# Eleven groups of matmuls on constants in TensorE's queue between the stages of a four-layer attention and expert network

## The chip, the cores and the metric

The kernel runs on one core of a Trainium2 chip. The metric is the device time of one execution in microseconds (us), the median of several. An engine works through its own queue in order: TensorE (PE in the profile, PEld for its weight loads), VectorE (DVE), ScalarE (ACT), GpSimd (POOL) and SyncE (SP, which starts DMAs). The engines wait for one another by semaphores alone. TensorE's clock has two levels, 2.4 GHz and 1.2 GHz; the profile shows the granted share, 1.00 or 0.50.

## What is computed

Sixteen sequences of 64 tokens (1024 rows of 128) pass through four layers. Each layer normalizes, attends to a context, adds, normalizes again, applies a feed-forward part and adds. Layer 0: 16-head causal attention, then dense experts. Layer 1: attention with rotated queries and keys, then 16 gated experts. Layer 2: one-head attention, then a mixture-of-experts attention with its own norms. Layer 3: masked attention, then experts that each choose 32 tokens.

```python
def layernorm(x): return (x - mean(x)) / sqrt(var(x) + 1e-5)
x = x + L0_xattn(layernorm(x), ctx);  x = x + L0_ffn(layernorm(x))
x = x + L1_xattn(layernorm(x), ctx);  x = x + L1_ffn(layernorm(x))   # top-4 of 16 experts
x = x + L2_xattn(layernorm(x), ctx);  x = x + L2_ffn(layernorm(x))   # moe attention, 8 head pairs
x = x + L3_xattn(ctx, layernorm(x), mask); x = x + L3_ffn(layernorm(x))
```

## The kernel before

Everything stays on the chip. The residual X lies with 128 tokens on the partitions, eight tiles of them; a half p is four tiles. Each engine's program is written out by hand, so its order is that of the code. PSUM has three slots of two banks, given to jobs in a fixed plan (`psum_plan`), and a fourth (ACC) for sums. `take(pe, name)` (L472) lets TensorE wait until the earlier job in the slot has been read; `wait_full` and `wait_read` wait for a job's matmuls or for its readers.

Between two stages stands a norm. DVE adds the last result to X, takes statistics (`stats_of`, L986), POOL takes the power -0.5 (L618), DVE scales into XN (`scale`, L997) and raises `xn_ready[p]`. TensorE's `rows_to_columns(n, p)` (L1518) takes slot `x.n.p`, waits for `xn_ready[p]` and transposes four tiles (L1525); ACT copies them to XT (L762 or L764), and the next matmuls read XT. While DVE and POOL work on the norm, TensorE has nothing to do.

The places that matter here, in order of the program:

- `s1.0`, the first scores of layer 1's attention (L1566 to L1583). They wait for the rotated queries (`q_ready`, from DVE L1096, L1106, L1109). Slot `s1.0` held `v1.0`, four reads by DVE at L1084.
- `x.3.0` and `x.3.1`, the columns for layer 1's experts. Behind them the routing matmuls (L1746) and the expert matmuls in three parts (L1536 to L1538, 128x512); DVE's `hidden` (L1243) multiplies their results.
- `x.4.0` and `x.4.1`, the columns for layer 2's attention: a mask matmul (L1772) and scores (L1775), a softmax, transposes (L1783), products (L1792).
- `x.5.0` and `x.5.1`, the columns for layer 2's gates (L1532), whose sigmoids are ACT L893.
- `x.6.0` and `x.6.1`, the columns for layer 2's last feed-forward (L1941, then L1947). Slot `x.6.1` held `v3.0`, the values of layer 3, which DVE reads at L1084 in the same stretch. L1941 goes into the slot that held `v3.1`, the last four of DVE's eight reads at L1084.
- `x.7.0`, the first half of layer 3's queries (L1629), then its scores (mask L1574, L1579), which DVE reduces at L1054.
- `x.8.0` and `x.8.1`, the columns for layer 3's router (L1963) and experts (L1536 to L1538 again, read by ACT L964).

Of the kernel before, what the change touches and what calls it, by code (L numbers as in the profile page):

```python
# [74 lines left out]
QKV = 256 + 1024  # L75
L3W = 3 * 16 * 128
L1_AT = 2 * L2W
L1_LAG = 4
TIE = 1e-37
L3_LAG = 3  # L80
# [176 lines left out]
def build(nc, io):  # L257
# [4 lines left out]
    with ExitStack() as ctx:  # L262
# [33 lines left out]
        sel = sb("sel_sb", [96, NSEL, P], BF16)  # L296
# [190 lines left out]
        def take(pe, name):  # L487

            if read_before[name]:
                pe.wait_ge(slot_read[slot_of[name]], read_before[name])  # L490
            return slot(name)
# [1022 lines left out]
        def _(pe):  # L1514
            def done(ins, name):
                ins.then_inc(full(name), 1)

            def rows_to_columns(n, p):  # L1518

                l = COLUMNS_OF[n]  # L1520
                name = f"x.{n}.{p}"
                s = take(pe, name)
                pe.wait_ge(xn_ready[p], l + 1)
                for t in range(4):
                    ins = pe.transpose(s[:, 128 * t:128 * t + 128], XN[LN_ROWS[l]][:, 4 * p + t, :], ident)  # L1525
                done(ins, name)
# [38 lines left out]
            def attention(i, q, wait_q, mask, v, then=()):  # L1565
                for t in range(T + 3):  # L1566
                    if t < T:
                        name = f"s{i}.{t}"
                        wait_q(t // 4)
                        pe.wait_ge(kx_ready, 8 * ATT[i] + t + 1)  # L1570
                        s = take(pe, name)
                        if mask is not None:
                            for n in range(2):
                                pe.matmul(half(s, n), identb, over(mask(t), 8), start=True, stop=True)  # L1574
                        for bb in range(2):
                            tok = 128 * t + 64 * bb
                            for n in range(2):
                                rows_n = slice(64 * n, 64 * n + 64)
                                ins = pe.matmul(half(s, n)[64 * bb:64 * bb + 64, :], q[rows_n, tok:tok + 64],  # L1579
                                                KX8[t % 2][rows_n, bb, :, :],  # L1580
                                                start=mask is None, stop=True, skip_group_check=True)
                                if bb == 1:
                                    done(ins, name)  # L1583
                    if t in then:
                        then[t]()
                    if 1 <= t <= T:
                        u = t - 1
                        name = f"p{i}.{u}"
                        pe.wait_ge(at_exp, 8 * ATT[i] + u + 1 + 2 * (i == 3))
                        s = take(pe, name)  # L1590
                        for hp in range(HP):
                            c = slice(128 * hp, 128 * hp + 128)
                            ins = pe.transpose(s[:, c], PB[:, u % 3, c], ident)  # L1593
                            if hp % 4 == 3:
                                done(ins, name)
                    if 2 <= t < T + 2:
                        u = t - 2
                        if u == 0:
                            v[1]()
                        wait_read(pe, f"p{i}.{u}", 2)  # L1600
                        if u >= 2:
                            pe.wait_ge(at_out, 8 * ATT[i] + u - 1)
                        for bb in range(2):
                            for hp in range(HP):
                                r, at = 32 * (hp % 4), 128 * (hp // 4) + 64 * bb
                                ins = pe.matmul(OT_acc[u % 2][r:r + 18, at:at + 64],
                                                VX[v[0]][:, 2 * u + bb, hp, :, :].rearrange("p j d -> p (j d)"),
                                                PT[u % 2][:, 128 * hp + 64 * bb:128 * hp + 64 * bb + 64],
                                                start=True, stop=True)
                        ins.then_inc(ot_full, 1)  # L1610
                    if t >= 3:
                        u = t - 3
                        pe.wait_ge(ot_read, 8 * ATT[i] + u + 1)
                        for g in range(2):
                            c = slice(128 * g, 128 * g + 128)
                            ins = pe.transpose(OR_acc[u % 2][:, c], OT[u % 2][:, c], ident)
                        ins.then_inc(acc_full, 1)
                    if i != 0 and t == 7:
                        turned_outputs(i, 0)
                    if i != 0 and t == 8:  # L1620
                        project_outputs(i, 0)
# [106 lines left out]

            rows_to_columns(2, 0)
            pe.wait_ge(ld_wb, 16)  # L1730
            project_values(1, weight("wv1"), [0])
            columns_there(2, 0)
            both = (("q1a", "wq1"), ("q1b", "wq1p"))
# [365 lines left out]
```

## Time and profile before

| what | value |
|---|---|
| median of 3 runs | 702.7 us (702.32 to 703.13) |
| the profiled execution, its own time | 702.55 us |
| its span, first to last instruction | 700.7 us |
| PE busy | 592.6 us, 85% of the span |
| DVE, ACT, POOL busy | 485.2, 231.0, 318.2 us |
| mean granted TensorE clock | 0.941 |

The clock is low in some slices of the first third and again behind 530 us. The middle, some 240 us of layer 2's expert attention, has the full clock throughout. An idle time in a row stands in brackets, with what ended it; a row of several instructions gives the time from the first's start to the last's end. A matmul's own time includes its way through the array, so the distance from start to start is what a queue of them costs.

### The profile page before, as it was taken

To read this page: it belongs to the slowest core of one execution; us is meant where nothing else is said; L and a number is where in the kernel's file an instruction comes from. 1 tells how busy PE (TensorE), PEld (TensorE's weight loads), DVE (VectorE), ACT (ScalarE), POOL (GpSimd) and SP (SyncE) were. 2 spreads that over 40 slices of the span, in tenths; PEclk is the share of its full clock that TensorE was granted. 3 is DMA by queue.
4 is the path that set the end of the run, shared out by engine and by line. 5 is a ranking of instruction groups with operands and counts; after the bars stand their busy time and mean duration, and the time that the engine had idled before them with its cause. 6 is when DMAs were issued, how large, how long until landed. Compare 5 with 4: busy or idle time off the path is not lost. (4 is left out here: it accounts for less than half of the span.)

```text
span 700.7 us, 12782 instructions
## 1 busy us (share of the span) xinstructions
PE 592.6 (85%) x5205; PEld 470.0 (67%) x5205; DVE 485.2 (69%) x821; ACT 231.0 (33%) x417; POOL 318.2 (45%) x286
## 2 busy tenths in 40 slices
PE   4696868779955987999999999999897588688996
PEld 1255735567853565988888888888894334556885
DVE  3887279766556768678778888878662766576664
ACT  0265426543323433213040403030204057253550
POOL 6332225000024288869696978778406257100000
PEclk9899989969987999899999999999999799799999
DMA  9900060000000109949595967777712000008301
GB/s 281 316 2 2 1 236 2 1 1 1 1 0 0 31 31 213 238 101 257 110 250 109 230 165 175 175 176 176 175 70 112 0 1 2 1 4 330 121 31 30
DMA packets 25993, 72.89 MB, mean 104 GB/s; under 512 B 5632, under 2 KB 11504, under 8 KB 25328
## 3 DMA queue, kind: packets, MB, share of 16 engines
q1 hardware_dynamic: 23248, 65.24, 35.5%
q10 hardware_dynamic: 2688, 6.84, 2.9%
q8 instruction: 41, 0.67, 0.4%
q14 instruction: 16, 0.13, 0.1%
HBM read 66.76 MB, written 1.11 MB: 97 GB/s over the span
## 5 line engine op out<-in xcount | busy, mean ns | idle before, releaser
L1671 PEld LDWEIGHTS psum<-stage,big 128*128 128x128 f32 x1280 | 152.8, 193 | 8.5 <-DVE big L1504 2.2
L1671 PE MATMUL psum<-stage,big 128*128 128x128 f32 x1280 | 155.4, 276 | 3.3 <-DVE big L1504 1.8
L618 POOL TENSOR_TENSOR rstd<-vareps,minus_half 128x4 f32<-128x4 f32 x22 | 22.3, 1014 | 176.1 <-DVE vareps L995 176.1
L692 POOL TENSOR_TENSOR big<-big 128x512 f32<-128x512 f32 x43 | 55.1, 1282 | 10.3 <-DVE big L1351 10.3
L1351 DVE TENSOR_TENSOR big<-psum,big 128x1024 f32<-128x1024 f32 x43 | 52.4, 1220 | 6.4 <-PE psum L1538 5.7
L1536 PE MATMUL psum<-KX_r,ctxR_sb_r 128*128 128x512 f32 x128 | 54.9, 429 | 0.0
L1538 PE MATMUL psum<-KX_r,PT_r 128*128 128x512 f32 x128 | 50.6, 395 | 0.0
L1537 PE MATMUL psum<-stage_r,PT_r 128*128 128x512 f32 x128 | 50.5, 394 | 0.0
L855 ACT ACTIVATE KX_r<-stage 128x1280 fp32r<-128x1280 f32 x8 | 10.2, 1273 | 105.0 <-DMA stage<-in_w_l 105.0
L906 ACT ACTIVATE PB<-PB,rsum 128x64 f32<-128x64 f32 x128 | 31.5, 334 | 40.4 <-DVE rsum L1343 40.4
L1536 PE MATMUL psum<-PT_r,stage_r 128*128 128x512 f32 x100 | 43.8, 438 | 0.0
L1525 PE MATMUL psum<-consts_sb,XN 128*128 128x128 f32 x72 | 16.3, 368 | 31.4 <-DVE XN L1001 25.4
L1593 PEld LDWEIGHTS psum<-consts_sb,PB 128*128 128x128 f32 x192 | 21.3, 144 | 31.0 <-ACT PB L787 30.8
L1054 DVE TENSOR_REDUCE mx<-psum 128x16 f32<-128x1024 f32 x24 | 29.3, 1223 | 18.1 <-PE psum L1579 18.0
L632 POOL TENSOR_TENSOR KX<-KT,headcol 128x1024 f32<-128x1024 f32 x16 | 31.5, 1973 | 18.7 <-PE psum L1579 17.5
L1593 PE MATMUL psum<-consts_sb,PB 128*128 128x128 f32 x192 | 27.1, 286 | 13.1 <-ACT PB L787 12.5
L787 ACT ACTIVATE PB<-PB 128x1024 f32<-128x1024 f32 x24 | 25.4, 1057 | 37.5 <-DVE PB L1055 37.5
L1525 PEld LDWEIGHTS psum<-consts_sb,XN 128*128 128x128 f32 x72 | 10.8, 185 | 37.6 <-issue 31.2
L686 POOL TENSOR_TENSOR QT<-QT,stage 128x1024 f32<-128x1024 f32 x8 | 18.9, 2369 | 34.0 <-DMA stage<-XT 31.5
L762 ACT ACTIVATE XT<-psum 128x512 f32<-128x512 f32 x14 | 8.3, 596 | 76.5 <-PE psum L1525 76.5
L693 POOL TENSOR_TENSOR big<-big 128x256 f32<-128x256 f32 x43 | 31.5, 732 | 3.4
L1364 DVE TENSOR_TENSOR big<-psum,VX 128x1024 f32<-128x1024 f32 x16 | 19.6, 1224 | 17.7 <-PE psum L1671 17.7
(275 smaller groups left out, 1376.0 us busy)
## 6 DMA issues: line engine op xcount, KB each, us to landing
stage<-in_w_l SPq DMA_DIRECT2D x16, 512.0 KB, 7.0
gate_ring<-kept_outputs SPq DMA_DIRECT2D x32, 256.0 KB, 8.5
VX<-kept_outputs SPq DMA_DIRECT2D x32, 256.0 KB, 4.9
stage<-in_w_l ACTq DMA_DIRECT2D x1, 4224.0 KB, 28.6
OC<-kept_outputs SPq DMA_DIRECT2D x16, 256.0 KB, 9.9
XT<-kept_outputs SPq DMA_DIRECT2D x16, 256.0 KB, 8.2
small<-kept_outputs SPq DMA_DIRECT2D x16, 256.0 KB, 7.6
PB<-kept_outputs SPq DMA_DIRECT2D x16, 256.0 KB, 6.1
```

Source lines behind the costliest of these rows:

```text
L632: pool.tensor_tensor(KX8[t % 2], over(src, HP, 2), over(over(headcol[:, :], S, 2), 2, 1), ALU.mult)\
L692: settle(pool.tensor_tensor(yb[:, :, 0:4, :], yb[:, :, 0:4, :], yb[:, :, 4:8, :], ALU.add))
L693: settle(pool.tensor_tensor(yb[:, :, 0:2, :], yb[:, :, 0:2, :], yb[:, :, 2:4, :], ALU.add))
L906: ins = act.activation(pb, pb, ACT.Copy, scale=rsum2[:, hp % 2, g:g + 1])
L1054: settle(dve.tensor_reduce(m, sc, AX.X, ALU.max))
L1351: dve.tensor_tensor(YG[n % 3].rearrange("p (g v) -> p g v", v=64), slot(name).rearrange("p (g v) -> p g v", v=64), over(GV[:, t, 16 * hp:1 ...
L1525: ins = pe.transpose(s[:, 128 * t:128 * t + 128], XN[LN_ROWS[l]][:, 4 * p + t, :], ident)
L1536: pe.matmul(out, w[1], x[0], start=True, stop=True, skip_group_check=True)
L1537: pe.matmul(out, w[0], x[1], start=False, stop=True, skip_group_check=True)
L1538: return pe.matmul(out, w[0], x[0], start=False, stop=True, skip_group_check=True)
L1593: ins = pe.transpose(s[:, c], PB[:, u % 3, c], ident)
L1671: ins = pe.matmul(ACC[:, 128 * t:128 * t + 128], x[:, 128 * t:128 * t + 128], w, start=first and t % 4 == 0, stop=True, skip_group_check=True)
```

## The change

Before the wait of eleven places TensorE gets matmuls that read nothing but `sel`, a bf16 table of zeros and ones that is loaded at the start. They write the slot that the next job overwrites, so that their results are never read. Their number is fixed: 20 before `s1.0`, 6 and 4 before `x.3.0` and `x.3.1`, 16 and 10 before `x.4.*`, 18 and 10 before `x.5.*`, 13 before `x.6.1`, 30 before `x.7.0`, 8 and 6 before `x.8.*`: 141 in all. Each is one 128x512 bf16 matmul. So that they can be placed, the slot is taken ahead of the waits for queries and keys in `attention`, and the wait for the load of `sel` moves to the front of layer 1.

```diff
+FILL = {(3, 0): 6, (3, 1): 4, (4, 0): 16, (4, 1): 10, (5, 0): 18, (5, 1): 10, (6, 1): 13, (7, 0): 30, (8, 0): 8, (8, 1): 6}
...
+            def keep_busy(s, n):
+
+                for _ in range(n):
+                    pe.matmul(s[:, 0:512], sel[:, 0, :], sel[:, 0:4, :].rearrange("p k n -> p (k n)"), start=True, stop=True,
+                              skip_group_check=True)
+
             def rows_to_columns(n, p):
 
                 l = COLUMNS_OF[n]
                 name = f"x.{n}.{p}"
                 s = take(pe, name)
+                keep_busy(s, FILL.get((n, p), 0))
                 pe.wait_ge(xn_ready[p], l + 1)
...
                         name = f"s{i}.{t}"
+                        s = take(pe, name)
+                        if i == 1 and t == 0:
+                            keep_busy(s, 20)
                         wait_q(t // 4)
                         pe.wait_ge(kx_ready, 8 * ATT[i] + t + 1)
-                        s = take(pe, name)
...
             rows_to_columns(2, 0)
             pe.wait_ge(ld_wb, 16)
+            pe.wait_ge(ld_sel, 16)
             project_values(1, weight("wv1"), [0])
```

On TensorE, at the start of layer 1's attention, before (L1736 the first queries, L1579 the scores, L1525 the transposes of `x.2.1`):

```order
L1736 MATMUL psum<-XT,wb_sb 128x512 [waits slot_read0,slot_read1]
L1736 MATMUL psum<-XT,wb_sb 128x512 [waits slot_read1]
L1579 MATMUL psum<-KX,QT 64x512 [waits slot_read2,kx_ready,q_ready]
L1579 MATMUL psum<-KX,QT 64x512 x3
L1525 MATMUL psum<-consts_sb,XN 128x128 [waits xn_ready1,slot_read0]
L1525 MATMUL psum<-consts_sb,XN 128x128 x3
```

The same place of TensorE in the change (later lines have moved down by 10 or so; L1522 is the new matmul):

```order
L1747 MATMUL psum<-XT,wb_sb 128x512 [waits slot_read0,slot_read1]
L1747 MATMUL psum<-XT,wb_sb 128x512 [waits slot_read1]
L1522 MATMUL psum<-sel_sb 128x512 [waits slot_read2]
L1522 MATMUL psum<-sel_sb 128x512 x19
L1589 MATMUL psum<-KX,QT 64x512 [waits kx_ready,q_ready]
L1589 MATMUL psum<-KX,QT 64x512 x3
```

The wait for the slot has gone from the scores to the first of the twenty; the scores keep the waits for keys and queries.

On TensorE, where layer 2's last feed-forward begins, before (L1525 the transposes of `x.6.0`, then of `x.6.1`):

```order
L1525 MATMUL psum<-consts_sb,XN 128x128 [waits xn_ready0,slot_read1]
L1525 MATMUL psum<-consts_sb,XN 128x128 x3
L1525 MATMUL psum<-consts_sb,XN 128x128 [waits xn_ready1,slot_read2]
L1525 MATMUL psum<-consts_sb,XN 128x128 x3
L1941 MATMUL psum<-XT,wb_sb 128x512 [waits slot_read0,slot_read1]
L1941 MATMUL psum<-XT,wb_sb 128x512
```

The same place of TensorE in the change:

```order
L1533 MATMUL psum<-consts_sb,XN 128x128 [waits xn_ready0,slot_read1]
L1533 MATMUL psum<-consts_sb,XN 128x128 x3
L1522 MATMUL psum<-sel_sb 128x512 [waits slot_read2]
L1522 MATMUL psum<-sel_sb 128x512 x12
L1533 MATMUL psum<-consts_sb,XN 128x128 [waits xn_ready1]
L1533 MATMUL psum<-consts_sb,XN 128x128 x3
L1952 MATMUL psum<-XT,wb_sb 128x512 [waits slot_read0,slot_read1]
```

The thirteen stand behind the wait for the slot that DVE's reads of `v3.0` free, and ahead of the transposes.

## Rows read from the trace of the kernel before

**Rows 1.** Stretches of the span: start:end, us; engines' busy us; then granted clock.

```profile
98.60:105.30 6.70, 6.01 (x20) 2.20 (x16) 3.37 (x4) 2.94 (x3) 1.90 (x1) 0.50 0.39 151
139.60:153.10 13.50, 9.83 (x36) 8.03 (x35) 8.22 (x31) 6.32 (x9) 1.98 (x2) 0.50 0.01 1
197.30:200.90 3.60, 0.00 (x0) 0.00 (x0) 2.93 (x15) 0.00 (x0) 1.01 (x1) 1.00 0.00 0
201.00:207.70 6.70, 4.09 (x17) 3.55 (x18) 2.36 (x13) 2.45 (x3) 1.01 (x1) 0.50 0.00 0
218.10:228.20 10.10, 6.08 (x13) 3.27 (x14) 5.28 (x20) 4.19 (x6) 3.96 (x3) 0.50 0.00 0
532.10:535.40 3.30, 3.15 (x4) 1.51 (x5) 0.00 (x1) 0.69 (x1) 3.22 (x2) 0.50 0.00 0
552.60:562.70 10.10, 6.04 (x17) 1.68 (x17) 5.92 (x27) 1.28 (x2) 4.40 (x3) 0.50 0.00 0
603.80:613.90 10.10, 8.02 (x30) 6.50 (x29) 5.01 (x19) 2.77 (x5) 1.01 (x1) 0.50 0.01 2
```

**Rows 2.** Instructions in order of time, TensorE, 238 us: start, us, what.

```profile
238.21 1.89 PE L1873 MATMUL psum<-VX,beaten 112*128 112x512 bf16 x8 [0.64 <-DVE VX L1373]
```

**Rows 3.** The same, TensorE, 146 us.

```profile
146.22 1.09 PE L1525 MATMUL psum<-consts_sb,XN 128*128 128x128 f32 x4 [0.64 <-DVE XN L1001]
```

**Rows 4.** The same, TensorE, 91 to 105 us.

```profile
91.14 1.98 PE L1736 MATMUL psum<-XT,wb_sb 128*128 128x512 f32 x4
98.00 1.51 PE L1579 MATMUL psum<-KX,QT 64*64 64x512 f32 x8 [4.87 <-DVE QT L1109]
...
101.24 3.78 PE L1629 MATMUL psum<-XT,wb_sb 128*128 128x512 f32 x4 [0.69 <-ACT XT L762]
```

**Rows 5.** The same, DVE, 92 us.

```profile
91.96 1.78 DVE L1084 TENSOR_TENSOR VX<-psum,rows_sb 64x256 f32<-64x256 f32 x4
```

**Rows 6.** The same, DVE, 154 us.

```profile
154.44 1.22 DVE L1243 TENSOR_TENSOR KX<-QT,psum 128x1024 f32<-128x1024 f32 x1 [0.91 <-PE psum L1538]
```

**Rows 7.** The same, TensorE, 206 to 224 us.

```profile
206.00 1.90 PE L1775 MATMUL psum<-ctxT_sb,XT 128*128 128x128 f32 x8
...
207.96 1.05 PE L1775 MATMUL psum<-ctxT_sb,XT 128*128 128x128 f32 x8
...
219.58 1.09 PE L1525 MATMUL psum<-consts_sb,XN 128*128 128x128 f32 x4 [4.33 <-DVE XN L1001]
223.21 1.09 PE L1525 MATMUL psum<-consts_sb,XN 128*128 128x128 f32 x4 [2.55 <-DVE XN L1001]
```

**Rows 8.** The same, ACT, 228 us.

```profile
227.75 1.02 ACT L893 ACTIVATE big<-psum 128x1024 f32<-128x1024 f32 x1 [0.85 <-PE psum L1532]
```

**Rows 9.** The same, TensorE, 530 to 541 us.

```profile
530.35 0.66 PE L1525 MATMUL psum<-consts_sb,XN 128*128 128x128 f32 x4 [3.29 <-DVE VX L1084]
532.25 8.69 PE L1941 MATMUL psum<-XT,wb_sb 128*128 128x512 f32 x16 [1.25 <-DVE VX L1084]
```

**Rows 10.** The same, TensorE, 555 to 567 us.

```profile
555.15 1.09 PE L1525 MATMUL psum<-consts_sb,XN 128*128 128x128 f32 x4 [7.07 <-DVE XN L1001]
556.93 2.07 PE L1629 MATMUL psum<-XT,wb_sb 128*128 128x512 f32 x2 [0.69 <-ACT XT L762]
...
560.76 1.99 PE L1579 MATMUL psum<-KX,QT 64*64 64x512 f32 x8
...
566.09 1.09 PE L1579 MATMUL psum<-KX,QT 64*64 64x512 f32 x8
```

**Rows 11.** The same, TensorE, 603 to 616 us.

```profile
603.51 0.92 PE L1525 MATMUL psum<-consts_sb,XN 128*128 128x128 f32 x4 [1.89 <-DVE XN L1001]
...
611.37 0.77 PE L1536 MATMUL psum<-PT_r,stage_r 128*128 128x512 f32 x1
...
614.02 0.40 PE L1536 MATMUL psum<-PT_r,stage_r 128*128 128x512 f32 x1
...
615.20 0.39 PE L1538 MATMUL psum<-PT_r,big_r 128*128 128x512 f32 x1
```

## The prediction

> **What bounds the kernel now.** I looked first at the granted clock by stretches, since matmuls that compute nothing can help only through it. Seven stretches at the places of the change have the clock at 0.50, that is 1.2 GHz instead of 2.4: 6.7 + 13.5 + 6.7 + 10.1 + 3.3 + 10.1 + 10.1 = 60.5 us, with TensorE busy for 43.2 us of them [rows 1]. What came before a fall is to be seen too: for 3.6 us TensorE did nothing at all, still with the clock at 1.00, and behind that stand 6.7 us at 0.50 [rows 1].
>
> Next came the waits of TensorE. The transposes of L1525 wait for DVE's XN, longest 4.33 before x.5.0 and 7.07 before x.7.0 [rows 7, 10], 2.55 before the second half x.5.1 [rows 7], and 0.64 before x.3.1 [rows 3], where slow matmuls stand in front; the scores s1.0 waited 4.87 for the queries [rows 4]. These waits are the work of DVE and POOL on a norm; no matmul shortens them. What can be won is the slow work behind them, as far as another engine waits for it. Last I read the order of time behind each place, to see that.
>
> **The price of one added matmul.** The nearest row is eight 128x512 bf16 matmuls at full clock: 1.89 us from the first start to the last end [rows 2], and a single 128x512 matmul shows 0.39 [rows 11], so the step is (1.89 - 0.39) / 7 = 0.214 us. At half clock three-part matmuls of the same width stepped (614.02 - 611.37) / 6 = 0.44, against (615.20 - 614.02) / 5 = 0.236 at full [rows 11]; so I bound the added ones by 0.214 and 0.43, and take 0.214 where the clock is still full when a group begins.
>
> With that most groups fit their waits. Sixteen: 3.42 in the idle 3.6 of rows 1. Eighteen: 3.85 in 4.33 [rows 7]. Thirty: 6.42 in 7.07 [rows 10]. Eight: 1.71 in 1.89 [rows 11]. Ten: 2.14 in 2.55 [rows 7]; x.4.1 is of the same form. The four of x.3.1 take 0.86 and the six of x.8.1 1.28, in waits that measured some 0.6 behind slow matmuls [rows 3]; a full clock ends the transposes ahead 0.43 earlier (below) and the routing matmuls between by up to half of their time, which makes the wait 1.07 at least, so the four fit, and the six are late by 0.2 at most. The twenty may start when DVE has read v1.0, at 91.96 + 1.78 = 93.74 [rows 5], and end at 93.74 + 4.28 = 98.02, where the scores began at 98.00 [rows 4]: with the passing of a semaphore a delay of 0.1. The thirteen fit nothing, see below.
>
> **What a full clock gives back, place by place.** Each difference is a row at 0.50 against its twin at 1.00; four transposes take 1.09 [rows 7] against 0.66 [rows 9], 0.43 less.
>
> - s1.0: scores 1.51 [rows 4] against 1.09 [rows 10], transposes 0.43, and the queries 3.78 against the same four on L1736, 1.98 [rows 4]: 0.42 + 0.43 + 1.80 = 2.65. They stand one behind the other and DVE's next turn waits for the last. Less the 0.1 of delay: 2.55.
> - x.3: the experts' matmuls run faster, but DVE's gates decide when the stage goes on. DVE had waited 0.91 for TensorE at its first product [rows 6]; with 0.43 of the transposes ahead of it, 1.34. The rest of the faster matmuls turns into a wait for DVE.
> - x.4: transposes 0.43, first half of the scores 1.90 against 1.05 [rows 7]: 1.28, which DVE's maxima wait for.
> - x.5: ACT waited 0.85 for the gates' matmuls [rows 8], and its chain begins with the transposes, 0.43: 1.28. More than that is held by ACT's own work.
> - x.6: a loss to begin with. The transposes of x.6.1 waited 3.29 not for XN but for DVE L1084 to free the slot [rows 9], and the thirteen stand behind that same wait. They fill nothing: they start at 530.35, take 2.78, and with the transposes' steps of 0.4 L1941 can start at 533.5 instead of 532.25, 1.3 late. In return L1941 loses its 3.3 us at half clock [rows 1], 1.65. If the clock is full the place wins 0.3; if it has already fallen in the unfilled 3.29, some five of the thirteen cost 0.43 and L1941 wins less: a loss of 1.4. I take a loss of 0.3.
> - x.7: transposes 0.43, scores 1.99 against 1.09 [rows 10], 0.90, and the two query matmuls, 2.07 [rows 10], half of what the four of s1.0 lost, 0.90: 2.23; DVE starts its maxima behind them.
> - x.8: transposes 0.43, and six three-part matmuls 2.65 against 6 x 0.236 = 1.42 [rows 11], 1.23: 1.66, which ACT's copy and all of the last layer follow.
>
> The sum is 2.55 + 1.34 + 1.28 + 1.28 - 0.3 + 2.23 + 1.66 = 10.0 us. The moved take costs nothing, as the scores needed the slot anyway; the wait for sel, loaded at the start, is long over.
>
> From this I take something off. The groups fill the waits for XN, but not the shorter ones behind: after the transposes TensorE waits for ACT's copy (0.69) [rows 4, 10], then for the next engine. At full clock the same matmuls fill less of the time than before, so a clock that was held up may fall a little later. The terms behind such a second wait are 0.85 (x.5), 1.80 (x.7) and 1.23 (x.8), 3.88 together; I take half as given back, 1.9. That leaves 8.1 us. The profiled execution took 702.55 us, so 694.45; the median of the runs is 0.15 above it: **694.6**. What is late next at these places is DVE and POOL with the norm itself.
>
> **The rivals.**
>
> *The clock falls a second time everywhere.* All of the 3.88 is given back, and x.3's 1.34 with its mere ten: 10.0 - 5.2 = 4.8, so 697.9. For it: the stretch at 139.6 has TensorE busy for 9.83 of 13.5 us and yet stays at 0.50 throughout [rows 1], so a fair amount of work does not bring the clock back. Against it: groups of full-width matmuls stand in front of each of these places. The Trainium skill, TensorE: Matmul & The Clock Gate, Part 4 (PE-mode transpose), says that transposes don't count as activity in the way matmuls do and don't bring on the full clock; by that rule this rival is what happens, since transposes open every place. No row here parts transposes from other work cleanly. Chance 0.18.
>
> *Every slow microsecond costs.* If TensorE set the end in all seven stretches, their 43.2 busy us [rows 1] would halve: 21.6 less, 681. Against it: rows 6 and 8 show other engines with chains of their own, in which TensorE is 0.91 and 0.85 late, not several. The same page, Part 1 (HAM oscillation), counts the cost as half of all time at the low level; by that the sum would be some 30 us and the time 672. Chance 0.03.
>
> *Slower: the constants do not hold the clock.* Then it falls when it fell before, in the middle of the groups, and what is left of them runs at 0.43 each in front of work that is due. x.5.0: begun at 215.25, thirteen done by 218.1, five more end at 220.25 against 219.58, 0.7 late. x.7.0: begun at 548.08, twenty-one done by 552.6, nine more end at 556.5 against 555.15, 1.3 late. The tens of x.4.1 and x.5.1: 4.3 in 2.55, 1.75 late each. The four of x.3.1 and six of x.8.1: 1.7 and 2.6 in some 0.6, 1.1 and 2.0 late. x.6.1: five of thirteen slow, L1941 at 535.2, 2.95 late, less its own 1.65, 1.3 late. With 0.1 at s1.0: 0.7 + 1.3 + 3.5 + 3.1 + 1.3 + 0.1 = 10.0 us, 712.7. It decides where the clock reads 0.50 before a group has ended. For it: the operands are mostly zeros. Against it: no row shows a fall behind dense full-width matmuls. Chance 0.05.
>
> *Nothing comes through.* The clock stays up, but other engines hold every place to within a few tenths: 702.7, or a gain too small to tell. Chance 0.04; a small gain of 2 or 3 us by half of this, another 0.04.
>
> **How the numbers follow.** Forecast 0.66, at 690 to 697; second fall 0.18, at 697.9; the small gain 0.04; halved work 0.03; nothing 0.04; slower 0.05. The runs before lie within 0.8 us, so 0.2% (1.4 us) is about what can be told from no change. Faster: 0.66 + 0.18 + 0.04 + 0.03 = 0.91; same 0.04; slower 0.05. The low end of the range is the full sum without give-back, with x.3 and x.6 at their better ends (x.3 up to 2.2, as eight slow matmuls lost 8 x 0.2 there beside the transposes; x.6 a gain of 0.3): 10.0 + 0.9 + 0.6 = 11.5, so 691, and a little for work that I left out: 690. The high end takes in the second fall and the bad end of x.6: 698.8.
>
> **What would show it.** In the profile of the changed kernel the clock should read 1.00 from 94 to 106, 197 to 207 and 548 to 556 us; the eighteen should end before XN is ready; four transposes should read 0.66 at x.4.0, x.5.0 and x.7.0; the thirteen should be seen to end behind 532, with L1941 later against the end of L1084 than before. DVE's first product in x.3 should wait for nobody. A clock of 0.50 while a group runs would make the prediction wrong; so would a place that wins its term and a wait of the same length behind it.

## The result, and the profile after

| | before | changed |
|---|---|---|
| median | 702.91 us (702.32 to 704.20, 4 runs) | 694.33 us (692.03 to 699.11, 4 runs) |
| the profiled execution, its own time | 702.55 | 695.06 |
| its span | 700.7 | 693.2 |
| mean granted clock | 0.941 | 0.974 |

The ratio is 0.9887, with a 95% interval of 0.984 to 0.9934. The forecast was 694.6. The total is right; several of its parts are not, as the trace tells, and two misses cancel in it.

The page of the changed kernel: busy time, share of the span and count of each engine, then the granted clock in the 40 slices.

```profile
PE 609.9 (88%) x5346; PEld 474.7 (68%) x5346; DVE 485.3 (70%) x821; ACT 231.1 (33%) x417; POOL 319.0 (46%) x286
...
PEclk9899999979999999999999999999999999999999
```

Its stretches, in the columns of [rows 1]:

```profile
94.00:106.00 12.00, 10.40 (x58) 3.92 (x58) 9.60 (x16) 2.94 (x3) 5.17 (x4) 1.00 0.72 283
139.20:144.50 5.30, 4.01 (x24) 2.14 (x23) 3.74 (x15) 1.23 (x2) 1.95 (x2) 1.00 0.00 0
144.60:154.70 10.10, 8.06 (x24) 6.55 (x25) 4.79 (x17) 5.27 (x7) 0.15 (x1) 0.50 0.00 0
197.70:207.50 9.80, 8.71 (x50) 5.01 (x50) 5.95 (x29) 2.12 (x3) 2.02 (x2) 1.00 0.01 2
212.90:216.10 3.20, 3.20 (x16) 2.83 (x15) 1.96 (x8) 0.00 (x0) 1.80 (x1) 0.50 0.00 0
277.70:281.00 3.30, 3.30 (x41) 3.18 (x38) 1.54 (x2) 0.00 (x0) 3.11 (x4) 0.50 1.03 240
526.90:530.20 3.30, 3.30 (x10) 1.42 (x9) 0.38 (x1) 0.00 (x0) 3.22 (x2) 0.50 0.00 0
544.40:556.00 11.60, 9.42 (x45) 3.95 (x47) 9.96 (x48) 1.28 (x2) 3.17 (x4) 1.00 0.00 1
595.20:598.40 3.20, 3.20 (x10) 1.41 (x10) 2.19 (x8) 0.00 (x0) 0.94 (x1) 0.50 0.00 0
```

At `s1.0`, `x.4` and `x.7` the constants hold 2.4 GHz. At `x.3` the clock is at 1.00 while the first group runs and falls at 144.55, behind the second. At `x.6` it falls in the middle of the thirteen (from 526.84 on). The first few of the eighteen at `x.5.0` and most of the eight at `x.8.0` run at 1.2 GHz as well. From 91 us to the last few us the clock stands at 0.50 for 71.7 us in before (the whole stretches of [rows 1], which are cut to a tenth inside their ends, and 252.1 to 255.5 and 279.4 to 286.3) and for 23.9 us here, the five stretches above.

TensorE's instructions in order of time, changed kernel (start, us, what, [idle before <- what ended it]):

```profile
95.17 4.49 PE L1522 MATMUL psum<-sel_sb 96*128 96x512 bf16 x20 [0.68 <-DVE VX L1085]
99.59 1.09 PE L1589 MATMUL psum<-KX,QT 64*64 64x512 f32 x8
100.61 0.66 PE L1533 MATMUL psum<-consts_sb,XN 128*128 128x128 f32 x4
...
103.31 1.12 PE L1639 MATMUL psum<-XT,wb_sb 128*128 128x512 f32 x2 [0.23 <-DVE PB L1056]
...
139.24 1.46 PE L1522 MATMUL psum<-sel_sb 96*128 96x512 bf16 x6
141.20 0.66 PE L1533 MATMUL psum<-consts_sb,XN 128*128 128x128 f32 x4 [0.51 <-DVE XN L1002]
142.64 1.04 PE L1757 MATMUL psum<-wb_sb,XT 128*128 128x16 f32 x8 [0.78 <-ACT XT L763]
143.52 1.02 PE L1522 MATMUL psum<-sel_sb 96*128 96x512 bf16 x4
145.95 1.12 PE L1533 MATMUL psum<-consts_sb,XN 128*128 128x128 f32 x4 [1.41 <-DVE XN L1002]
...
215.49 4.42 PE L1522 MATMUL psum<-sel_sb 96*128 96x512 bf16 x18
219.74 0.60 PE L1533 MATMUL psum<-consts_sb,XN 128*128 128x128 f32 x4
...
525.52 4.47 PE L1522 MATMUL psum<-sel_sb 96*128 96x512 bf16 x13 [3.30 <-DVE VX L1085]
...
530.46 7.03 PE L1952 MATMUL psum<-XT,wb_sb 128*128 128x512 f32 x16
...
559.96 1.09 PE L1589 MATMUL psum<-KX,QT 64*64 64x512 f32 x8
```

Twenty constants (the added matmuls; the rows show that they read 96 partitions, so they are 96x512 and not 128x512) at full clock give (4.49 - 0.39) / 19 = 0.216 us each, as priced (0.214). Scores and transposes have the short durations that were forecast, 1.09 and 0.66 instead of 1.51 and 1.09 [rows 4, 7]. But at `x.3` short waits remain: 0.51 and 0.78 us ahead of the group of four, at whose end the clock falls, and 1.41 behind it. And the thirteen stand behind a wait of 3.30 that is as long as before (3.29, [rows 9]).

To see where time was won, I compare when the same instruction starts in the two traces. The marks that are not among the rows above the prediction, first DVE (and at 636 us TensorE) in the kernel before:

```profile
138.89 0.38 DVE L993 BATCH_NORM_AGGREGATE meanvar<-stats 128x2 f32<-128x6 f32 x4
...
290.67 1.22 DVE L1364 TENSOR_TENSOR big<-psum,small 128x1024 f32<-128x1024 f32 x1 [0.66 <-PE psum L1671]
...
523.66 1.12 DVE L1001 TENSOR_SCALAR XN<-XN,meanvar,rstd 128x128 f32<-128x128 f32 x4 [0.61 <-POOL rstd L618]
...
544.61 0.69 DVE L1032 TENSOR_TENSOR XN<-XN,psum 128x512 f32<-128x512 f32 x1 [12.51 <-PE psum L1947]
...
636.15 2.05 PE L1671 MATMUL psum<-stage,big 128*128 128x128 f32 x16 [1.80 <-DVE big L1504]
```

The same marks, and those of [rows 2, 5, 6], in the changed kernel (that of [rows 10], 566.09, is the row at 559.96 above):

```profile
93.33 1.78 DVE L1085 TENSOR_TENSOR VX<-psum,rows_sb 64x256 f32<-64x256 f32 x4
...
138.31 0.38 DVE L994 BATCH_NORM_AGGREGATE meanvar<-stats 128x2 f32<-128x6 f32 x4
...
155.07 1.22 DVE L1244 TENSOR_TENSOR KX<-QT,psum 128x1024 f32<-128x1024 f32 x1 [1.79 <-PE psum L1546]
...
236.34 1.89 PE L1884 MATMUL psum<-VX,beaten 112*128 112x512 bf16 x8 [0.66 <-DVE VX L1374]
...
285.50 1.23 DVE L1365 TENSOR_TENSOR big<-psum,small 128x1024 f32<-128x1024 f32 x1 [0.66 <-PE psum L1681]
...
518.83 1.12 DVE L1002 TENSOR_SCALAR XN<-XN,meanvar,rstd 128x128 f32<-128x128 f32 x4 [0.62 <-POOL rstd L619]
...
541.17 0.69 DVE L1033 TENSOR_TENSOR XN<-XN,psum 128x512 f32<-128x512 f32 x1 [13.89 <-PE psum L1958]
...
628.66 2.05 PE L1681 MATMUL psum<-stage,big 128*128 128x128 f32 x16 [1.54 <-DVE big L1505]
```

From mark to mark the difference changes by what that stretch won or lost. The start-up, which the change doesn't touch, came out 1.4 us longer in this execution (91.96 against 93.33). The table has these differences in us for every kernel that ran, each profiled execution against the first profile of before (minus is faster); the last mark is TensorE's at 636.15.

| kernel | s1.0 | x.3 | x.4, x.5 | 238 to 291 | 291 to 524 | x.6 | x.7 | x.8 | sum |
|---|---|---|---|---|---|---|---|---|---|
| forecast (give-back not placed) | -2.6 | -1.3 | -2.6 | 0 | 0 | +0.3 | -2.2 | -1.7 | -10.0 |
| changed | -1.9 | **+1.2** | -2.5 | **-3.3** | +0.3 | **+1.4** | -2.7 | -1.3 | -8.9 |
| e1 the same again | -1.9 | +1.2 | -2.6 | -3.3 | +0.4 | +1.4 | -2.7 | -1.2 | -8.8 |
| e2 no thirteen | -1.9 | +1.1 | -2.4 | -2.3 | +0.4 | +0.9 | -2.7 | -0.3 | -7.2 |
| e3 early places only | -1.9 | +1.1 | -2.4 | -2.4 | +0.8 | +0.7 | +0.1 | +0.2 | -3.8 |
| e4 late places only | +0.6 | +0.5 | 0.0 | -2.0 | +0.1 | +1.4 | -2.7 | +0.1 | -2.0 |
| e5 24 at x.4.0 | -2.0 | +1.2 | -2.3 | -2.3 | +0.1 | +1.4 | -2.7 | +0.9 | -5.6 |
| e7 thirteen ahead of the wait | -1.9 | +1.1 | -2.4 | -0.4 | +0.2 | +0.1 | -2.7 | -0.7 | -6.8 |
| e9 nothing at x.3 | -2.0 | +0.9 | -3.0 | -5.0 | +0.2 | +1.4 | -2.7 | -0.4 | -10.5 |
| e10 before again | -1.3 | +0.6 | +0.1 | +0.1 | 0.0 | 0.0 | 0.0 | -0.3 | -0.9 |
| e13 x.3 filled to the end | -2.0 | -1.0 | -1.6 | -5.4 | 0.0 | -0.3 | -2.7 | -0.2 | -13.2 |
| e11 all waits, early half | -2.2 | -1.0 | -3.1 | -5.0 | +0.6 | +0.4 | +0.1 | +1.2 | -9.0 |
| e12 all waits, late half | +0.5 | -0.2 | -0.1 | -2.3 | +0.3 | -1.6 | -2.9 | -1.4 | -7.7 |
| e8 all waits | -2.2 | -1.0 | -3.1 | -4.5 | +0.6 | -1.6 | -2.9 | -1.3 | -16.0 |

Each line is one execution and need not stand for the median: those of e2 and e7 were the slowest of their runs, those of e9 and e13 the fastest. Where a kernel adds nothing ahead of a place (e10, e4 and e12 up to 291 us), the line still moves by -1.3 to +0.6 at `s1.0`, by -0.2 to +0.6 at `x.3` and by -2.3 to +0.1 between 238 and 291 us.

Three entries of the changed kernel stand out: `x.3` and `x.6` lost time, and 3.3 us were won between 238 and 291 us, where the change adds nothing. The experiments ask about these three.

### The profile page after: what moved, and what is told of

The parts are those of the page before. It is cut to its first block and busy times, and to the rows that moved or that the text cites. A ratio compares the mean times of both kernels' runs of the same rounds, so it can differ in the third digit from the quotient of the medians.

```text
span 693.2 us, 13054 instructions
## 1 busy us (share of the span) xinstructions
PE 609.9 (88%) x5346; PEld 474.7 (68%) x5346; DVE 485.3 (70%) x821; ACT 231.1 (33%) x417; POOL 319.0 (46%) x286
## 5 line engine op out<-in xcount | busy, mean ns | idle before, releaser
L1522 PE MATMUL psum<-sel_sb 96*128 96x512 bf16 x141 | 35.6, 407 | 4.0 <-DVE VX L1085 4.0
L1056 DVE TENSOR_TENSOR PB<-psum,mx 128x1024 f32<-128x1024 f32 x24 | 29.4, 1225 | 0.8
```

The lines of the kernel that those rows point to most:

```text
L1056: dve.tensor_tensor(PB[:, t % 3, :].rearrange("p (h k) -> p h k", h=H), sc, over(m, S, 2), ALU.subtract).then_inc(read(name), 1)
L1522: pe.matmul(s[:, 0:512], sel[:, 0, :], sel[:, 0:4, :].rearrange("p k n -> p (k n)"), start=True, stop=True, skip_group_check=True)
```

## The experiments

Medians are in us; a ratio is to the kernel before in the same series of runs, with its 95% interval.

**e1, the changed kernel again**, for the spread.

> The changed kernel once more. Theory (the gain is the clock at the filled places): median 692 to 697, with s1.0 about 2 us, x.4 and x.5 together about 2.5, x.7 about 2.5 and x.8 about 1.3 won again, x.6 between 0.3 won and 1.4 lost, x.3 between 1.3 won and 1.2 lost, by where the clock falls. Rival (a good part is luck: the 3.3 us won between 237 and 290 us, where nothing was changed, are a matter of where the clock fell in that one execution): the shift in that stretch differs from 3.3 by 2 us or more, and single times spread over 692 to 700.

694.20 (693.22 to 697.41, 6 runs), ratio 0.9875 (0.9852 to 0.9899). The table's line repeats that of the changed kernel to 0.15 us at every place, although this execution started 0.9 us sooner. The losses at `x.3` and `x.6` are no accident of one execution, and the 3.3 us between 238 and 291 came again, against what the rival said.

**e2, without the thirteen.**

```diff
-(5, 1): 10, (6, 1): 13, (7, 0): 30
+(5, 1): 10, (7, 0): 30
```

> Without the thirteen matmuls before x.6.1, which stand behind a wait for the slot. Theory: L1941 starts about 1.3 us earlier behind DVE's reads than with them and has the clock at 0.50 for 3.4 us; the kernel is 0 to 1.4 us faster than with all eleven groups, 0.3 slower at worst. Rival (the thirteen hold the clock and pay for themselves): 0.5 us or more slower than with all eleven.

693.35 (691.33 to 698.42, 5 runs), ratio 0.9851 (0.9823 to 0.9879); its interval overlaps that of e1, so the total does not tell. In the trace `x.6` still lost 0.9 us against before, with the clock at 0.50 from 528.3 to 535.1, twice as long as in before. So leaving the thirteen out does not make the place whole: their delay goes, and a longer fall comes in its place.

**e3 and e4, the halves of the change**: e3 keeps the groups ahead of 520 us, e4 those behind.

```diff
-FILL = {(3, 0): 6, (3, 1): 4, (4, 0): 16, (4, 1): 10, (5, 0): 18, (5, 1): 10, (6, 1): 13, (7, 0): 30, (8, 0): 8, (8, 1): 6}
+FILL = {(3, 0): 6, (3, 1): 4, (4, 0): 16, (4, 1): 10, (5, 0): 18, (5, 1): 10}
```

and for e4

```diff
-FILL = {(3, 0): 6, (3, 1): 4, (4, 0): 16, (4, 1): 10, (5, 0): 18, (5, 1): 10, (6, 1): 13, (7, 0): 30, (8, 0): 8, (8, 1): 6}
+FILL = {(6, 1): 13, (7, 0): 30, (8, 0): 8, (8, 1): 6}
...
-                        if i == 1 and t == 0:
-                            keep_busy(s, 20)
```

> Only the groups up to layer 2: s1.0, x.3, x.4, x.5. Theory: 2 to 2.5 at s1.0, x.3 from 1.3 won to 1.2 lost, 1.0 to 1.3 at x.4, 1.3 to 1.5 at x.5: 3.1 to 6.6 us, 696 to 700. If the 3.3 us between 237 and 290 us belong to the change: 693 to 696.5 and the shift there again 2.5 to 4.

> Only the groups of layer 2's last feed-forward and layer 3: x.6.1, x.7.0, x.8. Theory: x.6 from 1.4 lost to 0.3 won, x.7 2.2 to 2.7, x.8 1.2 to 1.7 won: 2.0 to 4.7 us, 698 to 701. Rival (the places do not add, a place won is waited away later): under 1.5 us.

e3: 699.50 (695.37 to 702.52, 10 runs), ratio 0.9936 (0.9912 to 0.9961). e4: 703.47 (700.49 to 707.99, 12 runs), ratio 1.0005 (0.9986 to 1.0024). The whole change won 9.4 us in this series (703.6 before, 694.2 in e1), its halves 4.1 and 0.1; e3 lies in its theory's range, e4 in its rival's. **The gains do not add up: 5 us appear only when both halves are there.** The traces show one side of it. In e4 `x.7` won its 2.7 us as in every kernel with the thirty, but the clock then fell at two places where it had not in the changed kernel (which fell at 595.11 instead):

```profile
609.90:613.20 3.30, 3.18 (x10) 2.40 (x9) 1.52 (x4) 0.31 (x1) 0.00 (x0) 0.50 0.00 0
637.20:640.50 3.30, 3.30 (x12) 2.82 (x11) 1.52 (x2) 0.00 (x0) 0.00 (x0) 0.50 1.03 397
```

The last row lies in layer 3's experts, which the change does not touch, and costs another 1.6 us behind the last mark of the table. e4 also keeps the moved `take` and the moved wait for `sel`, without the twenty: `s1.0` came out 0.6 slower there than in before (0.5 in e12), so what `s1.0` wins with the twenty does not come from the move.

**e5, eight constants too many at `x.4.0`.**

```diff
-(4, 0): 16,
+(4, 0): 24,
```

> The changed kernel with 24 constants in place of 16 at x.4.0 and nothing else: eight more at 0.18 us each hold TensorE up by some 1.2 to 1.5 us there. Theory 1 (gains and losses of single places add up): the time rises by that, to some 695.5 us against the 694.2 of the changed kernel run again, and every later stretch runs as before, only later. Theory 2 (the moment at which a stretch is reached decides where the clock falls in it, so gains of places don't add): the first group is held up by the same 1.2 to 1.5 us, but from some later fall on the time between two instructions is not that of the changed kernel: the total differs from 695.5 by over 1 us, to either side, and the stretches of low clock behind 230 us stand at other instructions. Should the falls move and the total stay within 1 us of 695.5, the two are not told apart by this run.

696.17 (693.08 to 698.44, 6 runs), ratio 0.9878 (0.9851 to 0.9905), beside e1's 0.9875: no difference that can be told, and the two theories are not told apart by the total. TensorE's rows show what the eight cost at their own place:

```profile
196.90 5.34 PE L1522 MATMUL psum<-sel_sb 96*128 96x512 bf16 x24
202.08 0.60 PE L1533 MATMUL psum<-consts_sb,XN 128*128 128x128 f32 x4
...
204.68 0.60 PE L1533 MATMUL psum<-consts_sb,XN 128*128 128x128 f32 x4
...
205.33 1.05 PE L1786 MATMUL psum<-ctxT_sb,XT 128*128 128x128 f32 x8
```

In e1 the first transposes start at 200.68, behind an idle 0.27, and the scores at 205.03, with an idle 0.82 ahead of the second transposes. Here the first transposes are 1.4 late, as expected (8 x 0.216 less the 0.27), but that idle 0.82 is gone, and the scores are 0.30 late, not 1.2 to 1.5. A group that is too long eats the slack of the next wait first. Later the clock fell at 249.6, 604.6 and 611.5, where it had not in e1.

**e7, the thirteen ahead of the wait for their slot**, written to ACC, which is free there.

```diff
                 name = f"x.{n}.{p}"
+                if (n, p) == (6, 1):
+                    keep_busy(ACC, 13)
                 s = take(pe, name)
```

> The thirteen constants of x.6.1 moved in front of the wait for its slot, written to another bank (that of the accumulators, free there), so that they lie inside the 3.29 us wait instead of behind it. Theory 1 (the thirteen lost time because they stood behind the wait, and the fall there goes once the wait is filled): the clock is at 1.00 through the transposes of x.6.1 and the sixteen of L1952, x.6 neither wins nor loses against before instead of losing 1.39 us, total 692 to 693.5 us against 694.2. Theory 2 (the clock falls near this place whether the wait is filled or not, because of what stands ahead of it): the low stretch of 3.41 us still begins between 520 and 532 us; the 0.8 to 1.4 us are won back by the missing delay alone, or paid in slower products, total 693.3 to 695.

692.87 (691.01 to 699.31, 6 runs), ratio 0.9854 (0.9821 to 0.9887). The total lies in theory 1's range, but does not differ clearly from e1's. TensorE's rows show the wait filled, down to 0.49 us from 3.30:

```profile
526.93 2.97 PE L1522 MATMUL psum<-sel_sb 96*128 96x512 bf16 x13
530.40 0.66 PE L1535 MATMUL psum<-consts_sb,XN 128*128 128x128 f32 x4 [0.49 <-DVE VX L1085]
532.30 8.75 PE L1954 MATMUL psum<-XT,wb_sb 128*128 128x512 f32 x16 [1.25 <-DVE VX L1085]
```

`x.6` lost nothing now (+0.1 instead of +1.4). Yet the clock still fell, at 532.20 instead of 526, behind the 1.25 us of waiting for DVE, and the sixteen took 8.75 as in before (8.69, [rows 9]). So the half of theory 1 that speaks of the delay holds, the half that speaks of the clock does not, in this execution. In e12 and e8 the same thirteen stand at the same place, the clock does not fall, and `x.6` wins 1.6. And in e13 they stand behind the wait as in the changed kernel, at full clock:

```profile
520.95 2.98 PE L1522 MATMUL psum<-sel_sb 96*128 96x512 bf16 x13 [3.30 <-DVE VX L1085]
```

There `x.6` wins 0.3. The four cases part the two costs: the place behind the wait costs 1.3 (+1.4 against +0.1 with a fall, -0.3 against -1.6 without), the fall 1.7 (+1.4 against -0.3, +0.1 against -1.6). Whether the clock falls is not settled by the group at this place alone.

**e9, nothing at `x.3`.**

```diff
-FILL = {(3, 0): 6, (3, 1): 4, (4, 0): 16,
+FILL = {(4, 0): 16,
```

> The changed kernel without the ten constants at x.3.0 and x.3.1. Theory 1 (the ten cost the 1.2 us that x.3 lost, because the clock falls behind them all the same and they delay the transposes at the low clock): without them x.3 comes out within 0.4 us of before, the later places as in the changed kernel, total some 693 us against 694.2. Theory 2 (the ten hold the clock up part of the way and the loss is that of the clock's own fall, which comes at 144 us with or without them): x.3 loses as much or more, with a low stretch of 10 to 14 us that begins 1 to 5 us earlier, and the total is 694 to 696 us.

695.02 (693.37 to 698.52, 6 runs), ratio 0.9877 (0.9856 to 0.9899). `x.3` lost 0.9 us without any constants, with the clock low from 141.24 to 154.89. That is nearer to theory 2, as is the total, though the loss is a little smaller than with the ten: they neither caused it nor prevented it. In before the low stretch is as long and lies from 139.50 to 153.15. Here the kernel is 0.6 us ahead and the stretch ends 1.7 us later, so it covers more of the expert matmuls, which TensorE does one behind the other and which take 0.63 instead of 0.39 under it.

**e13, `x.3` filled to the end.**

```diff
-FILL = {(3, 0): 6, (3, 1): 4,
+FILL = {(3, 0): 8, (3, 1): 9,
...
                 s = take(pe, "rt") if p == 0 else slot("rt")
+                keep_busy(half(s, 1), 3)
                 columns_there(3, p)
```

> The changed kernel with x.3's waits filled to the end: eight and nine constants in place of six and four, and three ahead of each copy of the columns (the waits of 0.69 to 0.78 us for ACT). Theory 1 (the clock fell at 144 us because the waits behind the ten were left open, 0.78, 1.41 and 0.69 us within 5 us): no low stretch between 135 and 160 us, x.3 wins 1.0 to 2.3 us instead of losing 1.2, total 691 to 692.5 against 694.2. Theory 2 (what stands ahead of x.3 has already decided the fall): a low stretch of 7 us or more still begins between 139 and 148 us, x.3 loses 0.5 to 1.5, total 693.5 to 695.5.

693.74 (690.00 to 694.61, 5 runs), ratio 0.984 (0.9816 to 0.9863). TensorE's rows:

```profile
138.50 1.89 PE L1522 MATMUL psum<-sel_sb 96*128 96x512 bf16 x8
...
140.96 0.81 PE L1522 MATMUL psum<-sel_sb 96*128 96x512 bf16 x3
141.81 1.07 PE L1758 MATMUL psum<-wb_sb,XT 128*128 128x16 f32 x8
142.72 2.10 PE L1522 MATMUL psum<-sel_sb 96*128 96x512 bf16 x9
145.21 0.66 PE L1533 MATMUL psum<-consts_sb,XN 128*128 128x128 f32 x4 [0.39 <-DVE XN L1002]
```

Its stretch and DVE's first product:

```profile
134.00:160.00 26.00, 23.09 (x143) 15.67 (x135) 19.07 (x84) 10.96 (x17) 2.41 (x2) 1.00 0.00 1
```

```profile
152.12 1.22 DVE L1244 TENSOR_TENSOR KX<-QT,psum 128x1024 f32<-128x1024 f32 x1
```

The clock stays at 1.00, the product waits for nobody, and `x.3` wins 1.0 us instead of losing 1.2. **At this place it is theory 1: the clock fell at `x.3` because waits of under 1 us were left open around the ten.** (Of the waits that the expectation names only the 0.78 can have done it, with the 0.51 ahead of the transposes; the 1.41 begins where the clock falls.) e8 and e11 fill `x.3` alike and win the same 1.0 without a fall; in all six executions with the ten alone and the same code ahead (changed, e1, e2, e3, e5, e7) it fell. The median did not follow: 693.74, where theory 1 expected 691 to 692.5, lies in theory 2's range. The profiled execution, at 690.0, was the fastest of five, with a granted clock of 0.984 where the others had 0.970 to 0.976; where these fell no trace shows.

**e8, constants in every wait that I could find**: e7, `x.3` as in e13, and 3 to 9 more in each of the short waits from `s1.0` on, 245 in all. Its core, other places alike:

```diff
                 rows_to_columns(n, p)
+                keep_busy(half(slot(f"x.{n}.{p}"), 1), 3)
                 columns_there(n, p)
...
             s = take(pe, "p2")
             for t in range(T):
+                if t == 0:
+                    keep_busy(s, 7)
...
                 s = take(pe, name)
+                if hp < 2:
+                    keep_busy(s, 8)
                 pe.wait_ge(roped, 2 * hp + 2)
```

> As the run with the thirteen in front of the wait, and constants also in the waits that the changed kernel leaves open (3 to 9 at each): ahead of the second copies of the columns, of the output projection, of the layers behind the attention, and eight and nine at x.3 in place of six and four. Theory 1 (every wait filled holds the clock, at no cost): most of the low stretches at 144, 212 and 595 us go, each 3.4 to 10 us long and worth about 0.2 to 0.3 us per us, so 2 to 5 us won: 688 to 692 us. Theory 2 (the falls come anyway, at about these moments, and the added constants stand in the way): the low time stays within 4 us of that of the changed kernel, and the total is 693 to 697 us.

**688.29** (685.24 to 690.55, 5 runs), ratio 0.9771 (0.9746 to 0.9796): the fastest version, theory 1. The whole span behind the start-up:

```profile
27.00:681.00 654.00, 608.64 (x5420) 470.90 (x5412) 470.94 (x787) 228.06 (x414) 306.52 (x269) 1.00 0.38 99
```

Not one low stretch in 654 us, and every stretch but the one from 291 to 524 us (+0.6) wins. The 16.0 us that it won from 91.96 on against the 71.7 us of low clock that it removed make 0.22 us per us; the changed kernel's 8.9 against 47.8 make 0.19. Single kernels lie further apart, from 0.12 (e4) to 0.32 (e12).

**e11 and e12, the halves of e8**, ahead of and behind 520 us (the diff of e8, cut there).

> Of the run with more places, only what stands ahead of 520 us (the eight early groups of it with the added ones up to the second scores), and before's waits left as they are behind that. Theory 1 (once every wait is filled so that the clock doesn't fall, stretches are apart from each other and gains add): the stretch up to 292 us wins 10 to 11 us as it did there, what lies behind wins or loses less than 1.5, total 692 to 694.5 us; together with the late half it adds up to the 15.3 us of both within 1.5. Theory 2 (even so the late part answers to when it is reached): the late part loses 2 to 4 us against before, total 694.5 to 697, and the halves don't add up.

> Of the run with more places, only what stands behind 520 us: x.6.1 in front of its wait, x.7.0, x.8, and the added ones behind it. Theory 1 (the late places of the change alone won nothing because of falls in waits that they left open, at 610 and 637 us; filled, they keep the gain): x.6 to the end wins 4 to 6 us, total 697 to 699.5. Theory 2 (the falls come with the moment, filled or not): a low stretch of 3.4 us or more still stands between 606 and 645 us and the total is above 700.

e11: 693.27 (692.04 to 694.62, 5 runs), ratio 0.9842 (0.9825 to 0.986). e12: 695.59 (694.68 to 696.77, 4 runs), ratio 0.9876 (0.9858 to 0.9894). The late part, from 523.66 on, wins 5.9 us in e12 and 5.8 in e8, although what stands ahead differs and e8 reaches it 10 us earlier. Left as in before, it comes out otherwise: in e11 it lost 1.6 us, with a low stretch of 6.8 us at `x.6` (519.6 to 526.4) where before has 3.4 (532.0 to 535.4). So theory 1 holds for the filled half of each and not for the unfilled one; e12's total is lower than both theories said; in its trace the unfilled early half won another 1.8. By the medians the halves win 11.3 and 9.0 where e8 wins 15.3, 5 us less than their sum, and theory 1's 1.5 fails. The traces' sums, 9.0 + 7.7 against 16.0, are less than 1 apart, with the unfilled halves' 1.6 lost and 1.8 won in them. Why the medians are further apart is open; e8's other executions had granted clocks of 0.985 to 0.996, so some of them do have falls, which no trace here shows.

**e10, the kernel before again.**

> The kernel before, unchanged, profiled a second time, to see how far one execution of it differs from another where the change touches nothing. Theory 1 (the 3.3 us that the changed kernel won between 237 and 290 us were won because that stretch was reached at another moment): a second execution of before may show other low stretches there too, but those at the places of the waits (98, 140, 198, 215, 552, 600 us) stand as in the first, and the time is within 2 us of 702.7. Theory 2 (the untouched stretch runs the same each time, and the constants' work ahead of it changes it): low at 252 to 255 and at 279 to 286 us as in the first profile, to within 1 us.

704.25, and two low stretches of it:

```profile
254.10:257.40 3.30, 3.30 (x28) 2.72 (x24) 2.14 (x2) 0.00 (x0) 3.06 (x5) 0.50 0.00 0
281.40:288.20 6.80, 5.28 (x72) 5.19 (x73) 1.93 (x3) 0.00 (x0) 6.49 (x8) 0.50 1.04 236
```

The execution lies 1.9 us later there than the first, and the low stretches 2.0 us later: the same instructions, as theory 2 said. Against it stands e12, where nothing is added ahead of 520 us either:

```profile
253.90:257.20 3.30, 3.30 (x28) 2.79 (x25) 2.05 (x2) 0.00 (x0) 3.06 (x5) 0.50 0.00 0
281.20:284.50 3.30, 3.18 (x60) 3.21 (x62) 0.76 (x1) 0.00 (x0) 3.14 (x4) 0.50 1.04 232
```

Its second stretch is half as long, and 2.3 us are won between 238 and 291 us (2.0 in e4). And five executions with the same program up to there (changed, e1, e2, e3, e7) won 3.3, 3.3, 2.3, 2.4 and 0.4. In e7 the start-up was 3.5 us longer, so that it reached 238 us within 0.3 us of before, and the clock fell at 252.31 and 279.61, as in before (252.13 and 279.44). But e2 came as near to before, at 238.03 against 238.21, and its second low stretch is half as long (279.15 to 282.56). So the moment, counted from the first instruction, does not decide either. Where nothing is added ahead of it, this stretch lost 0.1 to won 2.3 us; with constants ahead it won 0.4 to 5.4, in ten executions. How much of that the constants bring, and what decides where the clock falls, is not settled.

## Why the prediction was right, and where it was not

- **The mechanism held.** The clock is at 1.00 through the three stretches that were named (94 to 106, 197.7 to 207.5, 544.4 to 556), and four transposes take 0.60 to 0.66 at `s1.0` and `x.5.0`. The rival that the constants do not hold the clock, at 712.7, is refuted by the total and by e8. Their price was right, 0.216 for 0.214. But the prediction's own sign of being wrong, a clock of 0.50 while a group runs, came at three of the eleven groups: the eighteen, the thirteen and the eight.
- **`x.4`, `x.5`, `x.7`** came out as summed: 2.5 won for 2.56, 2.7 for 2.23. One sign failed without harm: the eighteen did not end before XN was ready. The clock had fallen at 212.8, so the first ones were slow, and the transposes started at 219.74 without a wait, some 0.5 late against 219.58 less the 0.37 that the kernel was ahead.
- **`x.8`** won 1.3 for 1.66, with the fall at 595.11 in its stretch.
- **`s1.0`** won 1.9 for 2.55. The scores started 0.2 late (forecast 0.1), and a new wait of 0.23 for DVE splits the queries. Before itself differs here by 1.3 from one execution to the next (e10), so the rest can't be told.
- **`x.3`** is the step that failed: "the four fit", "1.34", "DVE's first product in x.3 should wait for nobody". The four fit, but the product waited 1.79 us, and 1.2 us were lost. The prediction took something off for short waits behind `x.5`, `x.7` and `x.8`, and nothing for those around the ten (0.51, 0.78 and 1.41). e9 shows that the ten don't help by themselves, e13 that `x.3` wins once the waits around them are filled too. The term was nearly right for that version (1.0).
- **`x.6`** lost 1.4, the bad bound, for a forecast of 0.3. The order was read correctly (the thirteen behind the wait, L1952 late); the choice between the bounds was wrong: the clock fell in the thirteen, and the sixteen at L1952 ended late in spite of their 7.03 for 8.69. Both bounds were sized rightly: e13, with the same thirteen and no fall, won the 0.3 of the good one, and the two costs behind them measured 1.3 for the delay (priced 1.3) and 1.7 for the fall (priced 1.65).
- **The give-back** was of the right kind in the wrong place. Without it the places touched were to win 10.0; they won 8.9 + 0.3 - 3.3 = 5.9. The 4.1 missing are nearly the 3.88 of the second fall, but they are lost at `x.3` and `x.6`, not behind `x.5` and `x.7`. By the touched places alone the rival of a second fall everywhere, 697.9, was nearer than the forecast.
- **The total** came right because 3.3 us were won between 238 and 291 us, which the prediction had at nothing. That this filled the gap is luck: the term was not foreseen, e4 and e12 won 2.0 and 2.3 there with nothing added ahead, and e7 won 0.4 with the same groups. How much of the 3.3 is the change's own is open.
- On the cost of a slow microsecond: 0.19 to 0.22 us, by e8 and the changed kernel. The Trainium skill, TensorE: Matmul & The Clock Gate, Part 1 (HAM oscillation), counts half of the time at the low level; an estimate by that page for the 71.7 us that e8 removed is 36 us. The trace shows 16.0, and the measurement decides.
- On short waits: the Trainium skill, TensorE: Matmul & The Clock Gate, Part 1 (A second HAM failure mode: psum-queue depth-cycling), says that frequent small idle times between groups of matmuls make the clock swing between its levels. The trace agrees at `x.3`: full clock, waits of 0.51 and 0.78, 1.2 GHz from 144.55, and with the waits filled (e13) no fall.
- On transposes: `x.4` and `x.7` open with four of them and stay at 1.00. The Trainium skill, TensorE: Matmul & The Clock Gate, Part 4 (PE-mode transpose), says that they don't count as busy time in the same way; it did not bring the loss that the rival named at these places, and no run parts transposes from the constants ahead of them.

## What to carry to other kernels

Filling one wait and leaving the next short one open can move the fall of the clock instead of removing it, as at `x.3`; look at every wait around the place. The version that filled them all won 15.3 us by the medians, the changed kernel 8.6 and 9.4 in its two series. Gains that come through the clock can't be added up place by place, nor read from a half of a change: part of them appears in stretches that nobody touched, so the whole version has to be run, and more than one execution of it. A constant group belongs ahead of the wait that it is to fill (1.3 us at `x.6`), and a few matmuls too many cost little where the next wait has slack (0.3 us for eight at `x.4.0`).

## What the runs showed that I had not expected

Two programs were profiled twice. The low stretches of the changed kernel and e1 fall on nearly the same instructions, and so do those of before and e10 but for the first two. Yet falls came at other instructions, hundreds of us away, when something earlier had been changed. In e4 the clock fell at 637.2, in a stretch in which TensorE was busy for 3.30 of 3.30 us and ahead of which it had waited 2.15. And in a kernel that keeps TensorE busy 91% of the time instead of 85%, with 245 matmuls that compute nothing, the same work is done 2.3% sooner.
